# Ternary weight tiles of a BitLinear layer in two VectorE passes, with a store that converts to fp8

**Profiler page.** How to read it: one execution, slowest core, us unless ns; L and a number is a source line. 1 busy time by engine, 2 the same in 40 slices (tenths; PEclk the granted TensorE clock), 3 DMA queues, 4 the chain that set the end, 5 groups by cost and what they waited for, 6 DMA issues and landing times.

```text
span 2867.6 us, 46337 instructions; the slowest of 8 cores (2859.3 to 2867.6 us)
## 1 busy us (share of the span) xinstructions
PE 2770.1 (97%) x15957; PEld 1143.8 (40%) x15957; DVE 1487.4 (52%) x2431; ACT 1547.3 (54%) x1793; POOL 170.5 (6%) x178
## 2 busy tenths in 40 slices
PE   5999999998999999999999999999999999999998
PEld 2333333333444444444443333333334444444443
DVE  5577766764877637255553222222276572753541
ACT  2388888895544414133323888888853251431330
POOL 0000011113111000000000000000130100000000
PEclk9999999999999999999999999999999999999999
DMA  7487776547563333342550000000262333232233
GB/s 185 131 273 250 246 217 184 180 144 199 176 221 121 118 110 106 116 103 82 182 171 8 8 8 8 9 8 1 67 191 96 113 107 127 89 109 97 97 94 112
DMA packets 97662, 348.85 MB, mean 122 GB/s; under 512 B 10144, under 2 KB 14240, under 8 KB 82848
## 3 DMA queue, kind: packets, MB, share of 16 engines
q1 hardware_dynamic: 74944, 282.44, 31.2%
q0 software_dynamic: 22496, 63.45, 8.1%
HBM read 308.10 MB, written 50.33 MB: 125 GB/s over the span
## 4 chain that ended last, share of the span: by engine, by line
PE 86%; DVE 5%; DMA 4%; issue 3%; ACT 2%; POOL 0%; DVEq 0%; SPq 0%; POOLq 0%; ACTq 0%
PE ps_all L1173 28%; PE ps_all L1296 15%; PE ps_all L1112 10%; PE ps_all L1026 9%; PE ps_all L1090 8%; PE ps_all L1095 7%; PE ps_all L1019 3%; PE ps_all L1270 2%; PE ps_all L1234 2%; DMA s_x<-xr 1%; DMA wv<-w_v 1%; DMA xr<-x 1%; ACT exps L537 1%; DVE wst L764 1%; DVE wtmp L766 1%
## 5 line engine op out<-in xcount | busy, mean ns | idle before, releaser
L537 ACT ACTIVATE exps<-ps_all 128x1024 bf16<-128x1024 f32 x1024 | 1004.4, 1023 | 265.6 <-PE ps_all L1112 260.1
L1173 PE MATMUL ps_all<-gus,xi_fm 128*128 128x512 fp8e4 x4096 | 918.1, 379 | 5.9 <-DVE hbuf L832 5.9
L556 ACT ACTIVATE silu<-ps_all,col 128x512 f32<-128x512 f32 x256 | 176.5, 689 | 759.4 <-PE ps_all L1173 759.1
L1173 PEld LDWEIGHTS ps_all<-gus,xi_fm 128*128 128x128 bf16 x4096 | 391.4, 98 | 446.4 <-issue 10.2
L1296 PE MATMUL ps_all<-ds,hi_fm 128*128 128x512 fp8e4 x2048 | 452.1, 380 | 3.2 <-DVE hi_fm L987 3.2
L1112 PE MATMUL ps_all<-qk 64*128 64x512 bf16 x2048 | 400.0, 387 | 8.8 <-ACT exps L537 5.3
L1090 PE MATMUL ps_all<-exps,v_tm 128*64 128x512 bf16 x2048 | 404.4, 392 | 0.0
L1095 PE MATMUL ps_all<-exps,oneb 128*64 128x512 bf16 x2048 | 392.1, 379 | 0.0
L1026 PE MATMUL ps_all<-xn_fm,wqk 128*128 128x512 bf16 x1024 | 295.5, 384 | 6.0 <-DVE qk L668 6.0
L1296 PEld LDWEIGHTS ps_all<-ds,hi_fm 128*128 128x128 bf16 x2048 | 198.3, 98 | 234.6 <-issue 6.7
L668 DVE TENSOR_SCALAR qk<-ps_all,bqkc 128x512 bf16<-128x512 f32 x128 | 95.8, 749 | 351.6 <-PE ps_all L1026 351.3
(11 more groups left out here) (98 smaller groups left out, 1680.5 us busy)
## 6 DMA issues: line engine op xcount, KB each, us to landing
wst<-w_ffn SPq DMA_DIRECT2D x83, 1024.0 KB, 7.6
gus<-s_g SPq DMA_DIRECT2D x64, 512.0 KB, 3.9
gus<-s_u SPq DMA_DIRECT2D x64, 512.0 KB, 4.9
ds<-s_d SPq DMA_DIRECT2D x128, 256.0 KB, 3.0
xs<-x SPq DMA_DIRECT2D x32, 512.0 KB, 5.6
xr<-x SPq DMA_DIRECT2D x32, 512.0 KB, 5.2
s_x<-xr POOLq DMA_DIRECT2D x32, 512.0 KB, 5.3
rl<-s_x SPq DMA_DIRECT2D x32, 512.0 KB, 4.7
```

The lines of the kernel that those rows point to most:

```text
L537: mark(e.activation(exps[:, n % 4, :, :], PS[:, 2 * (n % 2):2 * (n % 2) + 2, :], AF.Exp, scale=ASCALE), "ex", s, n)
L556: mark(e.activation(silu[:, n % 2, :], PS[:, 2 * (n % 2), :], AF.Silu, scale=cl(c_gs + (g % 2) * GT + k)), "si", s, g, n)
L1173: m = e.matmul(PS[:, 2 * (n % 2) + u, :], xi_fm[:, g % 2, cc, k * 128:(k + 1) * 128], gus[:, fw % 2, u, cc * 512:(cc + 1) * 512], start=cc ...
```

**Old kernel.**

- median of 3 runs: 2868.2 us
- profiled execution, its own time: 2869.1 us
- its span, slowest core: 2867.6 us
- TensorE matmul busy: 2770.1 us (97%)
- VectorE busy: 1487.4 us (52%)
- ScalarE busy: 1547.3 us (54%)
- GpSimd busy: 170.5 us (6%)
- chain of waits, by engine: PE 86%, DVE 5%, DMA 4%, issue 3%, ACT 2%

**Task.**

```python
def _weight_quant(w):
    scale = 1.0 / jnp.clip(jnp.mean(jnp.abs(w)), 1e-05)
    wq = jnp.clip(jnp.round(w * scale), -1.0, 1.0) / scale
    return w + jax.lax.stop_gradient(wq - w)
def _act_quant(x):
    scale = 127.0 / jnp.clip(jnp.max(jnp.abs(x), axis=-1, keepdims=True), 1e-05)
    xq = jnp.clip(jnp.round(x * scale), -128.0, 127.0) / scale
    return x + jax.lax.stop_gradient(xq - x)
def _bitlinear(x, w):
    return jnp.einsum('bsi,oi->bso', _act_quant(x), _weight_quant(w))
...
x = x + attn(_layernorm(x))
h = _layernorm(x)
x = x + _bitlinear(silu(_bitlinear(h, w_gate)) * _bitlinear(h, w_up), w_down)
```

**Patch.** The multiplication by 1/mean and the lower of 1 and the result are one pass that writes int16 from f32; the maximum with -1 is a second pass, from int16 to bf16. The int16 tile and its bf16 tile share one place in SBUF, of which there are two where there were three fp8 tiles and one bf16 scratch tile. The wait for an earlier store moves from the last pass to the first, and it is for the store of the tile two before. The instruction that stores the tile (`t_store`) is as it was; its source is now bf16 and its target in HBM fp8.

```diff
--- before.py
+++ after.py
@@ -7,6 +7,7 @@
 F32 = mybir.dt.float32
 BF16 = mybir.dt.bfloat16
 F8 = mybir.dt.float8e4
+I16 = mybir.dt.int16
 AF = mybir.ActivationFunctionType
 ALU = mybir.AluOpType
 AX = mybir.AxisListType
@@ -46,7 +47,7 @@
 
 
 NU = 48
-NWS, NWQ = 4, 3
+NWS, NWQ = 4, 2
 
 
 TERN_W0, NA = 14, 35
@@ -155,8 +156,8 @@
     wsh = sb("wsh", [128, 2, 2048], F32, A + 40960)
     wqh = sb("wqh", [128, 2, 2048], F8, A + 57344)
     wth = sb("wth", [128, 2048], BF16, A + 61440)
-    wtmp = sb("wtmp", [128, 2048], BF16, J2)
-    wtq = [sb(f"wtq{i}", [128, 2048], F8, o) for i, o in enumerate((J2 + 4096, J2 + 6144, HK + 8192))]
+    wti = [sb(f"wti{i}", [128, 2048], I16, J2 + 4096 * i) for i in range(NWQ)]
+    wtq = [sb(f"wtq{i}", [128, 2048], BF16, J2 + 4096 * i) for i in range(NWQ)]
     dsb = sb("dsb", [128, 2, 512], F32, J2 + 8192)
     rl = sb("rl", [128, C], F32, J2 + 8192)
 
@@ -753,17 +754,15 @@
                 t = i // 16
                 x, q = wst[:, (NU + i) % NWS, :], wtq[i % NWQ][:]
                 if last:
-                    if i >= NWQ:
-                        e.wait_ge(*at(f"tq{i % NWQ}", i - NWQ))
                     e.wait_ge(*at("wtn", i, 1))
-                    mark(e.tensor_scalar(q, wtmp[:], -1.0, None, ALU.max, saturate=False), "wtn", i)
+                    mark(e.tensor_scalar(q, wti[i % NWQ][:], -1.0, None, ALU.max), "wtn", i)
                     return
                 e.wait_ge(*at(f"wst{(NU + i) % NWS}", NU + i))
                 if i == 0:
                     e.wait_ge(*at("wmean", "r"))
-                mark(e.tensor_scalar(x, x, cl(c_wr + t), MAGIC, ALU.mult, ALU.add), "wtn", i, 0)
-                e.wait_ge(*at("wtn", i, 0))
-                mark(e.tensor_scalar(wtmp[:], x, MAGIC, 1.0, ALU.subtract, ALU.min), "wtn", i, 1)
+                if i >= NWQ:
+                    e.wait_ge(*at(f"tq{i % NWQ}", i - NWQ))
+                mark(e.tensor_scalar(wti[i % NWQ][:], x, cl(c_wr + t), 1.0, ALU.mult, ALU.min), "wtn", i, 1)
 
             def wmean():
                 e.wait_ge(*now("wred"))
```

**Outcome.** Slower: a run takes 0.58% more time than it did.

| | before | after |
|---|---|---|
| median | 2868.1 us (4 runs) | 2884.9 us (4 runs) |
| ratio to before | | 1.0058, 95% interval 1.0035 to 1.0081 |
| profiled execution, span of the slowest core | 2867.6 us | 2886.2 us |
| TensorE busy | 2770.1 us | 2754.5 us |
| VectorE busy | 1487.4 us | 1426.0 us |

The kernel is slower by 0.58%, some 17 us, though VectorE has 61 us less to do; by the 2% measure that is no change, but the interval is clear of 1. Medians are over all runs of a kernel, while ratios and intervals leave out the runs in which one die or both had a clearly lower granted clock (one of the four after the change, 3146.8 us); without those the medians are 0.1 to 2.8 us lower (2882.2 us after the change), and one experiment has only two runs left, which are given singly and without an interval.

What follows compares the result with a forecast made beforehand. TensorE was taken as the bound in batch 0's attention. Five windows times 1.5 us of store wait made 7.5 us, with most of VectorE's 45 us saving off the path; it expected 2875 us, within 2862 to 2892.

Steps and rivals of the forecast that it cites:

- What could be won: Batch 0's attention, 375 to 640 us: a shorter VectorE stream can give back only TensorE's eviction waits, 8.4 us or 0.3%.
- The length of the int16 pass: VectorE's last pass per ternary tile, int16 to bf16, was taken as 1.22 us, as long as the present last pass.
- The wait for the store: In five three-tile windows the third tile may not begin before the first's store has landed, delaying the q/k eviction.
- Its size: Five three-tile windows times 1.5 us of later eviction make 7.5 us, with stores landing in the median 6.0 us.
- the 10.6 us: Longest store landing before the change; at it a window would lose 6 us, 30 us in all.
- The window that the prediction worked out: Third tile starts at 459.7 us, needs 1.28 + 1.22 us; eviction at about 462.2 us, 1.5 us later than now.
- The converting store: A store reading bf16 moves twice the bytes out of SBUF: a few us more; several times slower would mean slower, 5%.

**Why the change is slower, and what the prediction had right and wrong.**

The main cause is that only two tiles are in flight. Five of the attention's windows make three ternary tiles and not two; there the third tile must wait until the store of the first has landed, VectorE evicts the q/k product from PSUM only behind that tile, and TensorE, which bounds this stage, stands until then. TensorE's waits for this eviction grew from 6.5 to 21.8 us on the slowest core. With a third tile in flight, and nothing else altered, they were gone and the kernel took 2871.8 us instead of 2884.9 us (ratio to before 1.0007, interval 0.9982 to 1.0031, against 1.0058, 1.0035 to 1.0081). Two more things made the loss as large as it is. The converting store is slower: 8.3 against 6.0 us in the median. With two tiles in flight and VectorE writing fp8, so that the store converts nothing, TensorE's waits came to 13.6 us and the kernel took 2877.8 us; with three tiles in flight it was 2871.8 us with the converting store and 2863.5 us with the plain one. And a 2 MB store of projection weights stood ahead of one of the tiles' stores in the same queue, as it did before the change, when nobody waited for the tile's store: with it moved, and two tiles kept, that tile's store was through in 3.2 us and not in 13.3 us, and two runs took 2874.3 and 2877.7 us. With three tiles, the converting store and the 2 MB store moved, the kernel took 2860.4 us (ratio 0.9960, interval 0.9932 to 0.9987). The 2 MB store was moved in no kernel with the plain store, so how its gain divides between the two isn't shown.

- **What could be won.** The prediction said that shorter VectorE work can give back at most the 8.4 us that TensorE waits in the stage. Nearly right: with three tiles in flight and VectorE writing fp8, the two passes made the kernel 0.26% faster (interval 0.10 to 0.42%) and the projection began 4.2 us earlier in the mean of the cores. With three tiles, the converting store and the 2 MB store moved it was 0.40% (0.13 to 0.68%) and 8.8 us, though TensorE still waited 2.2 us for the exponentials. The bound left out the clock: before the change TensorE's granted clock had fallen to 0.60 and 0.55 in the 4 us after a wait of 2.0 us, and in this last kernel it stayed at 1.00. The rest of VectorE's 61 us was off the path.
- **The length of the int16 pass.** The prediction reckoned the pass from int16 to bf16 at 1.22 us, as long as the last pass of before; it took 0.694 us, so VectorE lost 61 us of work and not 45 us. The Trainium skill, "VectorE: DVE Perf Modes", section "The perf-mode tier table (the rule you actually need)", has 693 ns for a `tensor_scalar` of this size with bf16 tensors in SBUF and 1227 ns with fp32 ones. The traces have the first figure for int16 to bf16, 0.694 us, and the second for int16 to fp8, 1.227 us. Where the third tile waited for a store, an earlier VectorE could only wait longer; what the shorter pass took off was its own 0.5 us between the landing and the eviction.
- **The wait for the store.** Right in mechanism: the third tile waits for the first one's store, and the eviction and TensorE come behind it.
- **Its size: the step that missed.** The sum took 6.0 us for each landing, the median of before, and so 1.5 us for each of five windows, 7.5 us in all (1.4 us by its own figures). The measured loss is 16.6 us (0.58%). It arose in four of the five windows, the first four that make three tiles: there the first tiles' stores landed after 13.3, 7.4, 8.6 and 9.0 us, and TensorE's waits grew from 2.2, 0.3, 2.0 and 0.3 us to 10.6, 1.9, 5.7 and 3.6 us. In the fifth the store landed after 4.5 us and TensorE waited for no eviction, after the change as before; the fifth wait of before lay in a window with two tiles. The window that the prediction worked out is the second, and its 1.6 us came out close by luck: a landing of 7.4 us and not 6.0 us, but a pass of 0.69 us and not 1.22 us. Two things were wrong with the 6.0 us. It is a median over 35 stores where four decide: before the change these four landed after 10.6, 5.2, 4.4 and 7.0 us, the first with the 2 MB ahead of it, and the prediction used the 10.6 us only as a bound for the range. And it is a time of the plain store: with the landings of before, the same sum over these four windows comes to an estimated 9 us (6.0, 0.6, 0 and 2.4 us), still far from 16.6 us. With two tiles and the plain store the four landings were 11.3, 4.3, 3.9 and 7.7 us, so the longer landings came with the conversion.
- **The clock.** Not in the sum. In the last 5 us of the wait of 10.6 us TensorE's granted clock was 0.50, its level of 1.2 GHz, and for some 4 us after its restart it did 9 matmuls in 2 us instead of 16. Similar falls follow the waits of 5.7 and 3.6 us (0.81 to 0.85 and 0.71 in the 10 us around them). On the core that is slowest after the change the projection began 18.8 us later, of which 15.3 us are the longer waits; the half clock is what the trace offers for the other 3.5 us, but no run isolated it. The Trainium skill, "TensorE: Matmul & The Clock Gate", section "HAM oscillation — how this bites in real kernels", tells of a matmul engine that waits for data and starts again at half clock; the rows agree.
- **The converting store.** The prediction left it to the range as "a few us". The ratios give it 8.0 us with two tiles and 9.5 us with three, each uncertain by some 10 us, since two ratios of 0.25% enter; the start of the projection moves by 12.6 and 4.0 us, and TensorE's waits with two tiles are 21.8 against 13.6 us, which supports the sign. The bytes that the profile counts for the queue are unchanged, its packets rise by 64 for a tile. The Trainium skill, "DMA: Bandwidth & Descriptors", section "SWDGE vs HWDGE vs iDMA", has it that a DMA that converts can be issued from GpSimd alone; no run here tried another engine. The stores shared GpSimd's queue with the 2 MB store and the q weights before the change already.

The 2884.9 us fell into the predicted range of 2862 to 2892 us, and the forecast of no change by the 2% measure held. That is owed to the width of the range: its upper part was reckoned with 6 us in each of five windows, and what came was 8.4, 1.6, 3.7, 3.3 and 0 us. The sum of 7.5 us is less than half of the loss.

**What to carry to other kernels.**

When a change makes a producer shorter and takes a buffer away, price the wait that the missing buffer brings by the landing time of that very store, with all that stands ahead of it in its queue, not by a median; and if the change alters the store too, allow for its longer landing in the sum and not only in the range. Count how many tiles come back to back: here three came, a store took longer than the work on the other two, and three buffers were needed although two would have done for most windows. A large store that nobody waits for is better issued where no short one follows that someone does wait for.

**What the runs showed of the hardware.**

- The same 128x2048 store from bf16 to fp8, issued by GpSimd, landed in 3.2 us in window 15 with nothing large ahead of it in its queue and in 13.3 us right behind a 2 MB store. The 3.2 us are not its usual time: in the same run the next two stores, with no 2 MB ahead either, took 10.0 and 9.7 us, and the median was 8.4 us. The Trainium skill, "DMA: Bandwidth & Descriptors", section "Two DMAs through the same engine are not ordered", says that within one queue of one DMA engine descriptors start in order; the two landings in window 15 agree with that.
- Taking VectorE's wait away moved a wait elsewhere: with three tiles in flight a weight load of 128x1024 landed 25.4 us after its issue, where it took 12.3 us once the 2 MB store was out of its way.
- TensorE's granted clock stayed at 1.00 up to 406 us although the engine had stopped at about 403 us, was 0.50 from 408 us, and was back at 1.00 from 418 us after it had started again at 413.4 us. The length of the wait alone does not tell: before the change, on its slowest core, the clock fell to 0.60 and 0.55 in the 4 us after a wait of 2.0 us in window 21 and stayed at 1.00 after one of 2.2 us in window 15.
